# A hybrid layer on one core: where the row maxima of the attention are turned into the query tensor, and at which steps the side work of a group stands

## The chip, the cores and the metric

One core of a Trainium2 chip. The metric is device time of one execution in microseconds. Before the change the median of three runs is 1288.86 us (1288.56 to 1293.22).

The engines are named as in the profile: PE (TensorE, matrix products; PEld is its weight load), DVE (VectorE), ACT (ScalarE), POOL (GpSimd) and SP, which issues the transfers. Products land in PSUM, which DVE and ACT read; POOL works on SBUF alone.

## The reference

```python
x = L0_attn_a_x                                   # (4, 1024, 128) float32
x = x + attn_a(layernorm(x), ...)                 # a mixing stage
x = x + ffn(layernorm(x), router_w, w1, w2)       # 8 experts, top 2
x = x + attn_b(layernorm(x), Wq, bq, Wk, bk, Wv, bv, Wo, bo)
x = x + ffn(layernorm(x), router_w, w1, w2)

# attn_b, 16 heads of dimension 8, sequence 1024, batch 4
q = einsum('bse,hde->bhsd', x, Wq) + bq ; k, v likewise
w = softmax(einsum('bhsd,bhtd->bhst', q, k) / sqrt(8), axis=-1)
o = einsum('bhst,bhtd->bhsd', w, v)
return o.transpose.reshape(B, S, 128) @ Wo.T + bo
```

The change touches the code of `attn_b` alone.

## The kernel before

The attention works in 16 groups G = 4b + g: batch b, and four of its 16 heads (g = 0 to 3). A group has 16 steps. `scores` (L1267) computes, for one step, the scores of 128 keys against 512 queries for the four heads, transposed (keys on partitions), and ACT takes the exponential (L653). A softmax in this layout cannot find its row maxima on the way. So a first pass, one group ahead, computes the same scores with queries on partitions (`first_pass`, L1280), and DVE reduces them to maxima (`maxima`, L960): 2 reductions of 128x1024 elements a step. In the text, step k of group G is the step in which the exponentials of G and the maxima of G + 1 are made.

The maxima go into the queries as two further rows of the product's inner dimension, so that the exponential is taken of score minus maximum. After half a group's maxima (steps 7 and 15), `merge_maxima` on DVE joins the halves into `mxc` (L970); `minus_max` on POOL (L445 to L447) writes minus the maximum, split into a high part and a rest, into `MX`; PE transposes `MX` (`turn_maxima`, L1228, the task "turn"); ACT copies the result to SBUF as `turned` (L628); and POOL adds `turned` to the queries `Q` (`shift_queries`, L453). The turned half 0 of the next group is at step 11, half 1 at step 3 of its own group, ahead of the scores that need it at steps 0 and 8.

Two rings of PSUM banks tie the engines. The ring of ACT has three banks: four score blocks a step, and at most one side task of `act_task` ahead of the fourth: "proj" (a projection of 512 columns for the keys or queries of group G + 2, three products L1116 to L1118, taken by ACT L603, then split by POOL in two instructions, L433 and L436, called mask and add here), "v" (values), "rows", "ln", "turn". The ring of DVE has two slots of 1024 columns: two first-pass slots a step, and at most one task of `max_task` between them: "out" (a finished output block, turned by PE at L1233 and normalised by DVE at L976 and L978) and "wo" (the output projection, added by DVE at L986). PE may fill a slot only when DVE has taken the one two before it. The order of both rings and of each engine's instructions is written out by these two functions; nothing is scheduled at run time.

In every step PE runs: side task for ACT, half of the product with the values (L1296), the fourth score block, the first slot of the next step, its first score block, DVE's side task, the other half of the values product, a score block, the second slot, a score block. In groups with g = 0 or 1 and b < 3, DVE also normalises a block for the next batch at step 6 (`ln_norm`, four L705), and its transposes ("ln", L1026) come at step 10. In groups g = 0 with b > 0 the previous batch's "rows" come at steps 5 and 9 and "wo" at 13 and 14; in g = 3 with b < 3 "v" comes at 6 and 10. At step 1 and step 9 ACT copies a finished accumulator (`acc_out`, L642).

## Time and profile before

| what | value |
|---|---|
| median of three runs | 1288.86 us |
| lowest, highest | 1288.56, 1293.22 us |
| time of the profiled execution | 1293.22 us |
| its span, first to last instruction | 1291.4 us |
| mean granted PE clock | 0.96 |

The profiled execution is the slowest of the three; 1.8 us of it lie outside the span. The busy shares of the page are averages over the stages of the program. The loop with all five kinds of work runs from 364 to 1028 us of the span; the experts stages lie before 323 us and after about 1070 us. A timeline row begins with start and duration in microseconds, gives the engine, the line and the instruction, x and the number of instructions merged in it, and in brackets the idle time before it with what ended it.

### The profile page before, as it was taken

How to read it: one execution, taken by the hardware profiler on the slowest of the kernel's cores; microseconds unless marked ns; L12 is line 12 of the kernel's file. 1: busy time of each engine (PE TensorE's matmuls, PEld its weight loads, DVE VectorE, ACT ScalarE, POOL GpSimd, SP SyncE). 2: the span in 40 equal slices, each digit the busy share in tenths (PEclk: the TensorE clock that was granted, in tenths of full speed). 3: DMA queues.
4: the chain of work that ended last, by engine and by line, in shares of the span. 5: the costliest groups of instructions: out<-in, count | busy, mean ns of one | idle time of the engine just before them, and what ended most of it. 6: DMA issues, size and time to landing. Idle time of an engine off the chain costs nothing.

```text
span 1291.4 us, 25944 instructions
## 1 busy us (share of the span) xinstructions
PE 1201.4 (93%) x10003; PEld 737.2 (57%) x10003; DVE 1060.5 (82%) x2485; ACT 906.3 (70%) x1714; POOL 287.3 (22%) x328
## 2 busy tenths in 40 slices
PE   1779999998889999999999999999999999999998
PEld 0368999887434434444444444444444348899998
DVE  7668888887888898989898888988889816787886
ACT  1046556655158898888898888988888995656564
POOL 2032000003423333333332333332322100000000
PEclk9679999999569999999999999999999999999999
DMA  5100000000000000000000000000000000000000
GB/s 192 36 1 1 1 1 1 2 1 2 0 1 2 2 1 2 2 1 2 1 2 1 1 2 1 2 1 2 1 2 2 1 2 1 10 17 9 10 9 17
DMA packets 6137, 11.10 MB, mean 9 GB/s; under 512 B 1907, under 2 KB 3574, under 8 KB 5878
## 3 DMA queue, kind: packets, MB, share of 16 engines
q1 hardware_dynamic: 6014, 9.45, 2.2%
q8 instruction: 79, 1.29, 0.4%
q14 instruction: 44, 0.36, 0.1%
HBM read 7.28 MB, written 2.10 MB: 7 GB/s over the span
## 4 chain that ended last, share of the span: by engine, by line
PE 78%; DVE 13%; ACT 5%; issue 3%; DMA 1%; SPq 0%; DVEq 0%; ACTq 0%
PE acc L1296 17%; PE six L1127 17%; PE six L1267 10%; DVE mxp L960 8%; PE six L1116 6%; PE six L1118 6%; PE six L1117 6%; PE misc L1267 5%; ACT PB L653 3%; PE six L1280 2%; PE six L1233 1%; ACT SC L642 1%; PE six L1228 1%; DVE nt L670 1%; PE misc L1116 1%
## 5 line engine op out<-in xcount | busy, mean ns | idle before, releaser
L960 DVE TENSOR_REDUCE mxp<-six 128x2 f32<-128x1024 f32 x512 | 598.8, 1218 | 75.6 <-PE six L1280 73.6
L653 ACT ACTIVATE PB<-six 128x512 f32<-128x512 f32 x681 | 384.8, 599 | 60.8 <-PE six L1267 36.9
L1296 PE MATMUL acc<-PB,Vg 128*32 128x256 f32 x4096 | 328.2, 393 | 16.3 <-ACT SC L642 16.3
L1280 PE MATMUL six<-K,Q 32*128 32x512 f32 x1024 | 264.1, 519 | 14.5 <-DVE mxp L960 10.0
L1267 PE MATMUL six<-Q,K 32*128 32x512 f32 x681 | 272.2, 498 | 0.1
L1127 PEld LDWEIGHTS six<-w2s,PB 128*128 128x128 f32 x2048 | 246.9, 192 | 9.3
L1127 PE MATMUL six<-w2s,PB 128*128 128x128 f32 x2048 | 250.6, 276 | 0.0
L550 ACT ACTIVATE PB<-six 128x512 f32<-128x512 f32 x256 | 151.5, 599 | 141.1 <-PE six L1118 124.8
L653 ACT ACTIVATE PB<-misc 128x512 f32<-128x512 f32 x343 | 205.4, 599 | 23.2 <-PE six L1267 16.8
L1267 PEld LDWEIGHTS six<-Q,K 32*128 32x128 f32 x681 | 107.9, 183 | 143.0 <-ACT PB L653 74.5
L858 DVE SCALAR_TENSOR_TENSOR x<-six,wexp,x 128x128 f32<-128x128 f32 x512 | 143.8, 343 | 40.0 <-PE six L1127 38.3
L1267 PE MATMUL misc<-Q,K 32*128 32x512 f32 x343 | 170.9, 498 | 0.0
L1296 PEld LDWEIGHTS acc<-PB,Vg 128*32 128x32 f32 x4096 | 81.9, 108 | 142.5 <-issue 79.0
L903 DVE TENSOR_TENSOR PB<-PB 128x512 f32<-128x512 f32 x128 | 94.8, 740 | 42.2 <-ACT PB L550 38.1
L387 POOL TENSOR_TENSOR hTl<-VH,hTh 128x512 fp32r<-128x512 f32 x24 | 30.6, 1274 | 426.6 <-ACT hTh L516 426.6
L1280 PEld LDWEIGHTS six<-K,Q 32*128 32x128 f32 x1024 | 97.4, 189 | 32.5 <-DVE mxp L960 25.4
L1116 PE MATMUL six<-hTh,w1h 128*128 128x512 f32 x256 | 111.0, 434 | 0.0
L1267 PEld LDWEIGHTS misc<-Q,K 32*128 32x128 f32 x343 | 62.7, 183 | 71.5 <-ACT PB L653 35.1
L1118 PE MATMUL six<-hTl,w1h 128*128 128x512 f32 x256 | 101.7, 397 | 0.0
L1117 PE MATMUL six<-hTh,w1l 128*128 128x512 f32 x256 | 101.4, 396 | 0.0
L433 POOL TENSOR_TENSOR tr<-SC,cst 128x512 fp32r<-128x512 f32 x64 | 67.0, 1047 | 108.6 <-ACT SC L603 108.6
L555 ACT ACTIVATE PB<-PB 128x512 f32<-128x512 f32 x128 | 80.6, 630 | 4.0
(235 smaller groups left out, 1146.4 us busy)
## 6 DMA issues: line engine op xcount, KB each, us to landing
x<-in_x SPq DMA_DIRECT2D x4, 512.0 KB, 5.7
SC<-in_w_om SPq DMA_DIRECT2D x1, 2048.0 KB, 14.3
out<-x SPq DMA_DIRECT2D x8, 256.0 KB, 2.0
VH<-in_w SPq DMA_DIRECT2D x1, 1024.0 KB, 9.4
Vg<-in_wqs SPq DMA_DIRECT2D x1, 256.0 KB, 7.3
Vg<-in_wks SPq DMA_DIRECT2D x1, 256.0 KB, 6.6
cst<-in_cst SPq DMA_DIRECT2D x1, 81.5 KB, 3.5
nwb<-in_nw SPq DMA_DIRECT2D x1, 64.0 KB
```

The lines of the kernel that those rows point to most:

```text
L550: act.activation(relu_b[:, q % 4, :], big[:, q % 2, :], ACT.Relu).then_inc(G_("relu_done"), 1)
L653: act.activation(PB[:, s % 3, j, :], scores, ACT.Exp).then_inc(G_("act_taken"), 1)
L858: ins = dve.scalar_tensor_tensor(out=xt, in0=big[:, 2 + e % 2, i * D:(i + 1) * D], scalar=wexp[:, i * E + e:i * E + e + 1], in1=xt, op0=AL ...
L903: dve.tensor_tensor(sq_b[:, 2 * (e % 2), :], rl, rl, ALU.mult).then_inc(G_("sqv_done"), 1)
L960: dve.reduce_max(dst, taken_slot("max", s, i).rearrange("p (a n) -> p a n", a=2), AX.X).then_inc(G_("max_taken"), 1)
L1116: pe.matmul(dst, wh, hh, start=True, stop=False)
L1117: pe.matmul(dst, wl, hh, start=False, stop=False)
L1118: return pe.matmul(dst, wh, hl, start=False, stop=True)
L1127: ins = pe.matmul(big[:, 2 + e % 2, i * D:(i + 1) * D], sq_b[:, 2 * (e % 2) + c, i * P:(i + 1) * P], w2s[:, CH * e + c, :], start=(c == 0) ...
L1267: pe.matmul(bank, K[rows, G % NG, t * P:(t + 1) * P], Q[rows, G % NG, u * BLK:(u + 1) * BLK], start=True, stop=True).then_inc(G_("act_fill ...
L1280: ins = pe.matmul(slot[:, c * BLK:(c + 1) * BLK], Q[rows, G % NG, t * P:(t + 1) * P], K[rows, G % NG, th * BLK:(th + 1) * BLK], start=True ...
L1296: ins = pe.matmul(acc[RB * j:RB * (j + 1), n], Vg[:, G % 2, t, j, :], PB[:, s % 3, j, n], start=(t == 0 and half == 0), stop=(t == TPB - 1 ...
```

## The change

The chain of the maxima is moved. `minus_max` now runs on DVE right behind the last reduction of steps 7 and 15, as three linked instructions on 128x16 elements: join, minus (L931) and rest (L932); `merge_maxima`, the buffers `mxr` and `turned` and three semaphores are gone. The turned maxima take a slot of DVE's ring instead of a bank of ACT's, and DVE adds them to `Q` straight from PSUM (the task "turn" in `side_task`). POOL keeps only the splits, the values, the low parts and the bias.

The steps of the side tasks are new: "proj" at 4, 5, 6, 7 instead of 0, 4, 8, 12; "turn" at 2 and 11 instead of 3 and 11; "rows" at 3 and 8; "v" at 9 and 10; "wo" at 9 and 10; "ln" at 14. And PE fills DVE's side slot behind, no longer ahead of, the first half of the values product.

```diff
--- before.py
+++ after.py
@@ -64,19 +64,15 @@
 
     G, kk = divmod(s, STEPS)
     if G < 0:
-        return ("v", kk) if kk < 2 else ("proj", 1, kk - 2) if kk < 6 else ("turn", 0, 0) if kk == 11 else None
+        return ("v", kk) if kk < 2 else ("proj", 1, kk - 2) if kk < 6 else None
     b, g = divmod(G, NG)
-    if kk == 3:
-        return "turn", G, 1
-    if kk == 11 and G + 1 < GROUPS:
-        return "turn", G + 1, 0
-    if kk % 4 == 0 and G + 2 < GROUPS:
-        return "proj", G + 2, kk // 4
-    if g == 0 and b > 0 and kk in (5, 9):
+    if g == 0 and b > 0 and kk in (3, 8):
         return "rows", b - 1, kk // 8
-    if g == 3 and b < B - 1 and kk in (6, 10):
-        return "v", 2 * b + 2 + kk // 8
-    if g < 2 and b < B - 1 and kk == 10:
+    if kk in (4, 5, 6, 7) and G + 2 < GROUPS:
+        return "proj", G + 2, kk - 4
+    if g == 3 and b < B - 1 and kk in (9, 10):
+        return "v", 2 * b + 2 + kk - 9
+    if g < 2 and b < B - 1 and kk == 14:
         return "ln", 2, 2 * b + 2 + g
     if G == GROUPS - 1 and kk == 8:
         return "ln", 3, 0
@@ -87,14 +83,20 @@
 
     G, kk = divmod(s, STEPS)
     if G < 0:
-        return None
+        return ("turn", 0, 0) if kk == 11 else None
     b, g = divmod(G, NG)
+    if kk == 2:
+        return "turn", G, 1
+    if kk == 11 and G + 1 < GROUPS:
+        return "turn", G + 1, 0
     if kk == 12:
         return "out", 2 * G
-    if kk == 3 and G:
+    if g == 0 and b == 0:
+        return None
+    if kk == 3:
         return "out", 2 * G - 1
-    if g == 0 and b > 0 and kk in (13, 14):
-        return "wo", b - 1, kk - 13
+    if g == 0 and kk in (9, 10):
+        return "wo", b - 1, kk - 9
     return None
 
 
...
@@ -436,22 +433,6 @@
                 pl.tensor_tensor(dst, qf[:, task % 2, :], tr[:, task % 2, :].bitcast(F32), ALU.add
                                  ).then_inc(G_("qk_split"), 1)
 
-            link = Chain(pl, G_("pool_step"))
-
-            def minus_max(G, half):
-
-                pl.wait_ge(G_("mx_merged"), 2 * G + half + 1)
-                mh = MX.rearrange("p t (j r) -> p t j r", r=RB)
-                link(pl.tensor_scalar(mh[:, :, :, 24].bitcast(F32R), mxc[:], -1.0, None, ALU.mult))
-                link(pl.tensor_tensor(mxr[:], mxc[:], mh[:, :, :, 24], ALU.add))
-                pl.tensor_scalar(mh[:, :, :, 25], mxr[:], -1.0, None, ALU.mult).then_inc(G_("mx_ready"), 1)
-
-            def shift_queries(G, half):
-
-                pl.wait_ge(*act_taken("turn", G, half))
-                qh = Q[:, G % NG, half * BLK:(half + 1) * BLK]
-                pl.tensor_tensor(qh, turned[:], qh.bitcast(F32), ALU.add).then_inc(G_("q_shifted"), 1)
-
             low_part(2, 0)
             split_out(0, 0)
             low_part(2, 1)
@@ -462,41 +443,26 @@
             group_values(0)
             for t in range(4):
                 split_out(1, t)
-            minus_max(0, 0)
             pl.wait_ge(G_("cbb_ready"), 1)
             bias_block(0)
             bias_block(1)
-            shift_queries(0, 0)
-            minus_max(0, 1)
 
             for G in range(GROUPS):
                 b, g = divmod(G, NG)
-                if G + 2 < GROUPS:
-                    split_out(G + 2, 0)
                 if g < NG - 1:
                     if G:
                         pl.wait_ge(G_("pv_done"), STEPS * G)
                     group_values(g + 1)
-                shift_queries(G, 1)
                 if G + 2 < GROUPS:
-                    split_out(G + 2, 1)
-                if G + 1 < GROUPS:
-                    minus_max(G + 1, 0)
-                if G + 2 < GROUPS:
-                    split_out(G + 2, 2)
+                    for t in range(4):
+                        split_out(G + 2, t)
                 if g < 2 and b < B - 1:
                     low_part(2, 2 * b + 2 + g)
                     bias_block(2 * b + 2 + g)
-                if G + 1 < GROUPS:
-                    shift_queries(G + 1, 0)
-                if G + 2 < GROUPS:
-                    split_out(G + 2, 3)
                 if g == NG - 1 and b < B - 1:
                     pl.wait_ge(*act_taken("v", 2 * b + 3))
                     pl.wait_ge(G_("pv_done"), STEPS * G)
                     group_values(0)
-                if G + 1 < GROUPS:
-                    minus_max(G + 1, 1)
 
             low_part(3, 0)
             for n in range(1, NBLK):
@@ -622,10 +588,6 @@
                                    ).then_inc(G_("act_taken"), 1)
                 elif task[0] == "proj":
                     proj_out(*task[1:])
-                elif task[0] == "turn":
-                    if 2 * task[1] + task[2]:
-                        act.wait_ge(G_("q_shifted"), 2 * task[1] + task[2])
-                    act.activation(turned[:], taken_bank(*task), ACT.Copy).then_inc(G_("act_taken"), 1)
                 elif task[0] == "rows":
                     act.activation(oT2[:, task[2] * BLK:(task[2] + 1) * BLK], taken_bank(*task), ACT.Copy
                                    ).then_inc(G_("act_taken"), 1)
@@ -960,14 +922,15 @@
                 dve.reduce_max(dst, taken_slot("max", s, i).rearrange("p (a n) -> p a n", a=2),
                                AX.X).then_inc(G_("max_taken"), 1)
 
-            def merge_maxima(s, half):
-
-                n = 2 * (s // STEPS + 1) + half
+            def minus_max(s, half):
+
                 dve.wait_ge(*max_taken("max", s, 1))
-                if n:
-                    dve.wait_ge(G_("mx_ready"), n)
                 tq = slice(TPK * half, TPK * (half + 1))
-                dve.tensor_tensor(mxc[:], mxp[:, 0, tq], mxp[:, 1, tq], ALU.max).then_inc(G_("mx_merged"), 1)
+                link(dve.tensor_tensor(mxc[:], mxp[:, 0, tq], mxp[:, 1, tq], ALU.max))
+                mh = MX.rearrange("p t (j r) -> p t j r", r=RB)
+                link(dve.tensor_scalar(mh[:, :, :, 24].bitcast(F32R), mxc[:], -1.0, None, ALU.mult))
+                dve.scalar_tensor_tensor(out=mh[:, :, :, 25], in0=mxc[:], scalar=-1.0, in1=mh[:, :, :, 24],
+                                         op0=ALU.mult, op1=ALU.subtract).then_inc(G_("mx_ready"), 1)
 
             def normalise(i, turned):
 
@@ -989,11 +952,14 @@
                 task = max_task(s)
                 if task is None:
                     return
-                slot = taken_slot(*task)[:, 0:BLK]
-                if task[0] == "out":
-                    normalise(task[1], slot).then_inc(G_("max_taken"), 1)
+                turned = taken_slot(*task)[:, 0:BLK]
+                if task[0] == "turn":
+                    qh = Q[:, task[1] % NG, task[2] * BLK:(task[2] + 1) * BLK]
+                    dve.tensor_tensor(qh, turned, qh.bitcast(F32), ALU.add).then_inc(G_("max_taken"), 1)
+                elif task[0] == "out":
+                    normalise(task[1], turned).then_inc(G_("max_taken"), 1)
                 else:
-                    add_output(task[1], task[2], slot).then_inc(G_("max_taken"), 1)
+                    add_output(task[1], task[2], turned).then_inc(G_("max_taken"), 1)
 
             experts(0)
             dve.wait_ge(G_("mx_zeroed"), 1)
...
@@ -1262,7 +1228,7 @@
                 u, t = divmod(kk, TPB)
                 bank = free_bank("exp", s, j)
                 if j == 0 and t == 0:
-                    pe.wait_ge(G_("q_shifted"), 2 * G + u + 1)
+                    pe.wait_ge(*max_taken("turn", G, u))
                 rows = slice(RB * j, RB * (j + 1))
                 pe.matmul(bank, K[rows, G % NG, t * P:(t + 1) * P], Q[rows, G % NG, u * BLK:(u + 1) * BLK],
                           start=True, stop=True).then_inc(G_("act_filled"), 1)
@@ -1304,9 +1270,6 @@
                     return
                 if task[0] == "v":
                     values(task[1] % 2, free_bank(*task)).then_inc(G_("act_filled"), 1)
-                elif task[0] == "turn":
-                    pe.wait_ge(*mx_taken(*task[1:]))
-                    turn_maxima(free_bank(*task)).then_inc(G_("act_filled"), 1)
                 elif task[0] == "proj":
                     if task[2] in (0, 2) and task[1] % NG == 0:
                         pe.wait_ge(G_("hlo_ready"), NBLK + 2 * (task[1] // NG) + task[2] // 2 + 1)
@@ -1321,7 +1284,10 @@
                 task = max_task(s) if s < STEP1 else None
                 if task is None:
                     return
-                if task[0] == "out":
+                if task[0] == "turn":
+                    pe.wait_ge(G_("mx_ready"), 2 * task[1] + task[2] + 1)
+                    turn_maxima(free_slot(*task)).then_inc(G_("max_filled"), 1)
+                elif task[0] == "out":
                     pe.wait_ge(G_("acc_stored"), task[1] + 1)
                     turn_output(free_slot(*task)).then_inc(G_("max_filled"), 1)
                 else:
@@ -1344,9 +1310,9 @@
                     first_pass(s + 1, 0)
                 if 0 <= s + 1 < STEP1:
                     scores(s + 1, 0)
-                fill_for_max(s + 1)
                 if s > 0:
                     times_values(s - 1, 0)
+                fill_for_max(s + 1)
                 if 0 <= s + 1 < STEP1:
                     scores(s + 1, 1)
                 if s + 1 < STEP1 - STEPS:
```

On DVE, in a group with `ln_norm`, from the step before it to the second half's end. `six` is PSUM, `mxp` the maxima, `hb` the normalised block, `rc` and `SC` the output block. Before:

```order
L960 TENSOR_REDUCE mxp<-six 128x2 x7
L705 TENSOR_SCALAR hb<-x,mv,rs 128x128 x4
L960 TENSOR_REDUCE mxp<-six 128x2 x2
L970 TENSOR_TENSOR mxc<-mxp 128x16
L960 TENSOR_REDUCE mxp<-six 128x2 x9
```

and now:

```order
L922 TENSOR_REDUCE mxp<-six 128x2 x7
L667 TENSOR_SCALAR hb<-x,mv,rs 128x128 x4
L922 TENSOR_REDUCE mxp<-six 128x2 x2
L929 TENSOR_TENSOR mxc<-mxp 128x16
L931 TENSOR_SCALAR SC<-mxc 128x16
L932 SCALAR_TENSOR_TENSOR SC<-mxc,SC 128x16
L922 TENSOR_REDUCE mxp<-six 128x2 x7
L958 TENSOR_TENSOR Q<-six,Q 128x512
L922 TENSOR_REDUCE mxp<-six 128x2 x2
```

Two small instructions stand behind the join, and seven reductions later the addition to `Q`.

On POOL, over most of a group (`tr` and `qf`, printed as SC, belong to the split; `hTl` is the low part of a normalised block). Before:

```order
L433 TENSOR_TENSOR tr<-SC,cst 128x512
L436 TENSOR_TENSOR K<-SC,tr 128x512
L387 TENSOR_TENSOR hTl<-VH,hTh 128x512
L416 TENSOR_TENSOR x<-x,cbb 128x512
L453 TENSOR_TENSOR Q<-turned,Q 128x512
L433 TENSOR_TENSOR tr<-SC,cst 128x512
L436 TENSOR_TENSOR Q<-SC,tr 128x512
L445 TENSOR_SCALAR SC<-mxc 128x16
L446 TENSOR_TENSOR mxr<-mxc,SC 128x16
L447 TENSOR_SCALAR SC<-mxr 128x16
```

and now:

```order
L420 TENSOR_TENSOR Vg<-VH,cst 128x32x8
L430 TENSOR_TENSOR tr<-SC,cst 128x512
L433 TENSOR_TENSOR K<-SC,tr 128x512
L430 TENSOR_TENSOR tr<-SC,cst 128x512
L433 TENSOR_TENSOR Q<-SC,tr 128x512
L430 TENSOR_TENSOR tr<-SC,cst 128x512
L433 TENSOR_TENSOR K<-SC,tr 128x512
L430 TENSOR_TENSOR tr<-SC,cst 128x512
L433 TENSOR_TENSOR Q<-SC,tr 128x512
L384 TENSOR_TENSOR hTl<-VH,hTh 128x512
L413 TENSOR_TENSOR x<-x,cbb 128x512
```

The four splits of a group stand in a row.

On PE, a piece of steps 2 and 3 of a group in the middle (`acc` is the accumulator of the values product, `SC` under `cst` the block that is transposed). Before:

```order
L1280 MATMUL six<-K,Q 128x512 x2
L1267 MATMUL six<-Q,K 128x512
L1233 MATMUL six<-cst,SC 128x128 x4
L1296 MATMUL acc<-PB,Vg 32x256 x4
L1267 MATMUL six<-Q,K 128x512
L1280 MATMUL six<-K,Q 128x512 x2
L1267 MATMUL misc<-Q,K 128x512
L1228 MATMUL six<-cst,SC 128x128 x4
L1296 MATMUL acc<-PB,Vg 32x256 x4
```

and now:

```order
L1262 MATMUL acc<-PB,Vg 32x256 x4
L1199 MATMUL six<-cst,SC 128x128 x4
L1233 MATMUL six<-Q,K 128x512
L1246 MATMUL six<-K,Q 128x512 x2
L1233 MATMUL misc<-Q,K 128x512
L1262 MATMUL acc<-PB,Vg 32x256 x4
```

The turned output stands behind the values product and the turned maxima are a step earlier, in the other ring.

## Rows read from the trace of the kernel before

**Rows 1.** The page's first part

```profile
PE 1201.4 (93%) x10003; PEld 737.2 (57%) x10003; DVE 1060.5 (82%) x2485; ACT 906.3 (70%) x1714; POOL 287.3 (22%) x328
```

**Rows 2.** Waits, 364:1028 (total us, times, longest us)

```profile
DVE mxp L960 <- PE six L1280: 69.2, 145, 1.2
...
PE six L1233 <- DVE mxp L960: 4.5, 15, 0.7
```

**Rows 3.** Windows (busy and count: PE, PEld, DVE, ACT, POOL; PEclk; DMA)

```profile
377.00:1028.00 651.00, 625.73 (x6207) 269.60 (x6206) 580.11 (x610) 574.75 (x1081) 210.40 (x253) 1.00 0.01 1
```

**Rows 4.** Timeline of VectorE, plain group G = 6

```profile
634.75 2.35 DVE L960 TENSOR_REDUCE mxp<-six 128x2 f32<-128x1024 f32 x2
...
649.08 6.88 DVE L960 TENSOR_REDUCE mxp<-six 128x2 f32<-128x1024 f32 x6 [0.78 <-PE six L1280]
655.99 0.17 DVE L970 TENSOR_TENSOR mxc<-mxp 128x16 f32<-128x16 f32 x1
656.08 2.35 DVE L960 TENSOR_REDUCE mxp<-six 128x2 f32<-128x1024 f32 x2
...
666.48 1.23 DVE L960 TENSOR_REDUCE mxp<-six 128x2 f32<-128x1024 f32 x1 [0.40 <-PE six L1280]
...
668.30 1.23 DVE L960 TENSOR_REDUCE mxp<-six 128x2 f32<-128x1024 f32 x1
...
677.23 1.22 DVE L960 TENSOR_REDUCE mxp<-six 128x2 f32<-128x1024 f32 x1
```

**Rows 5.** Timeline of PE, first-pass blocks of G = 5, steps 4 to 6

```profile
601.15 0.50 PE L1280 MATMUL six<-K,Q 32*128 32x512 f32 x2
...
604.28 0.50 PE L1280 MATMUL six<-K,Q 32*128 32x512 f32 x2
...
606.46 0.50 PE L1280 MATMUL six<-K,Q 32*128 32x512 f32 x2
```

**Rows 6.** Timeline of PE, G = 6, steps 2 and 3

```profile
640.12 0.64 PE L1296 MATMUL acc<-PB,Vg 128*32 128x256 f32 x8 [0.57 <-ACT SC L642]
...
642.64 0.63 PE L1233 MATMUL six<-cst,SC 128*128 128x128 f32 x4 [0.28 <-DVE mxp L960]
```

**Rows 7.** Timeline of VectorE, G = 5

```profile
590.52 2.35 DVE L960 TENSOR_REDUCE mxp<-six 128x2 f32<-128x1024 f32 x2
...
609.39 1.11 DVE L705 TENSOR_SCALAR hb<-x,mv,rs 128x128 f32<-128x128 f32 x4
610.41 2.35 DVE L960 TENSOR_REDUCE mxp<-six 128x2 f32<-128x1024 f32 x2
```

**Rows 8.** Timeline, VectorE and POOL, G = 5, step 4

```profile
601.72 2.36 DVE L960 TENSOR_REDUCE mxp<-six 128x2 f32<-128x1024 f32 x2 [0.37 <-PE six L1280]
...
604.64 1.04 POOL L433 TENSOR_TENSOR tr<-SC,cst 128x512 fp32r<-128x512 f32 x1 [1.63 <-ACT SC L603]
...
605.76 1.28 POOL L436 TENSOR_TENSOR Q<-SC,tr 128x512 fp32r<-128x512 f32 x1
```

**Rows 9.** Timeline of VectorE and POOL, first experts stage

```profile
316.86 0.17 DVE L668 TENSOR_SCALAR rs<-rs 128x4 int32<-128x4 int32 x1
316.86 1.29 POOL L436 TENSOR_TENSOR K<-SC,tr 128x512 fp32r<-128x512 f32 x1
317.06 1.11 DVE L670 TENSOR_TENSOR nt<-rs 128x4 f32<-128x4 f32 x1
318.12 1.03 POOL L433 TENSOR_TENSOR tr<-SC,cst 128x512 fp32r<-128x512 f32 x1
318.21 0.96 DVE L671 SCALAR_TENSOR_TENSOR nt<-nt,ve 128x4 f32<-128x4 f32 x1
```

**Rows 10.** Line 986 on VectorE, ns min/median/max

```profile
L986 DVE TENSOR_TENSOR x<-six,x x6: 680/686/692, 582.4 to 942.5; 128x512 f32<-128x512 f32 x6
```

**Rows 11.** Timeline of VectorE, G = 14

```profile
989.65 8.03 DVE L960 TENSOR_REDUCE mxp<-six 128x2 f32<-128x1024 f32 x7
...
1028.69 0.18 DVE L970 TENSOR_TENSOR mxc<-mxp 128x16 f32<-128x16 f32 x1
```

8 lines of the change are left out of this document (2 added, 6 removed).

## The prediction

> **What bounds the kernel now.** I read the page's busy shares, then the waits of the attention loop, then timelines of single groups. The page has PE busy for 93% and DVE for 82% of the span [rows 1]: the reader is to see two engines near their limit, and an average that does not say which one ends a step. In the loop the waits go both ways. DVE waits 69.2 us for first-pass slots; PE waits for DVE's reductions too, 4.5 us in 15 waits ahead of the turned outputs alone [rows 2]. So PE sets the pace more often, and DVE has about 4.6 us of idle time in each of the 15 groups. The granted clock is full from 377 us on [rows 3].
>
> The timelines give the price of a step. Seven merged reductions take 8.03 us [rows 11], of which the last lasts 1.22 [rows 4], so their pitch is 6.81 / 6 = 1.135 and DVE's step 2.27. PE's bare step is 606.46 - 604.28 = 2.18 (below 2.17), with a projection 604.28 - 601.15 = 3.13 [rows 5]. Hence bare steps are DVE's by 0.1 and projection steps PE's by 0.86. Other PE prices: 0.63 for four transposes, with 0.28 of wait for DVE's slot ahead of the output's at step 3, and 0.57 of wait for the accumulator copy at steps 1 and 9 [rows 6]. A task between two reductions makes 668.30 - 666.48 = 1.82 out of 1.13 [rows 4]; that is 0.69, though its own two instructions are shorter, because PE refills the slot only when the reduction before is finished. The same 1.82 against a full step of 2.27 says how far PE can run ahead of DVE: 0.45.
>
> A plain group (G = 2, 6, 10, 13) lasts 677.23 - 634.75 = 42.48 us [rows 4]. I check the prices by walking it: each step costs the larger of DVE's price and PE's less the lead PE has saved, and the lead grows by the difference up to 0.45. That gives 2.68, 2.74, 2.27, 3.64, 3.13, 2.27, 2.27, 2.47, 2.68, 2.74, 2.27, 2.73, 3.76, 2.27, 2.27, 2.47, in all 42.66. The walk is 0.2 too long; only differences of two walks are used.
>
> **The change, part by part.** *The maxima's chain on DVE.* The join costs DVE 656.08 - 649.08 less six pitches, 6.81, or 0.19 [rows 4]; I use 0.20. Two linked instructions of this size start 0.20 apart [rows 9], so the three cost 0.64 with the wait for the last result: 0.44 more, twice a group. The addition to `Q` has the form of the output addition, 0.69 [rows 10], and sits in the ring like "out", so 0.69 of DVE's step, twice a group. I bound it by 0.6 (overlap with the next reduction) and, if POOL held it up, 1.3 more, the length of a POOL addition [rows 8]. In all DVE gets 2.26 us a group. What goes are ACT's copies and POOL's four instructions a half. ACT's bank ring then has a side task less, but PE makes the same four transposes, and POOL waits more than it works, so I give nothing for them (if a copy of ACT did end a step, 0.6 a half would come back). The new waits hold nothing up: behind PE's "turn" stand DVE's next slot and three score blocks, but the maxima are ready more than two steps before.
>
> *The projections in a row.* Steps 4 to 7 become PE's, 3.13 each. The lead is spent once instead of three times, and DVE is idle 0.86 in each.
>
> *PE's order at "out".* The 0.28 wait goes; 4.5 us in all [rows 2]. But the step is now DVE's, 2.27 + 0.69 = 2.96, against 2.80 for PE.
>
> Walk of the new plain group, steps 0 to 15: 2.27, 2.29, 2.96, 2.96, 2.84, 3.13, 3.13, 3.13, 2.27, 2.64, 2.27, 2.96, 2.96, 2.27, 2.27, 2.91. Sum 43.26, so +0.6. The same for g = 3, since its two "v" lie on bare steps in both kernels, and for G = 12, whose "rows" and "wo" do too. In G = 3 DVE also has statistics and a chain of 11 linked small instructions at steps 8 and 10, 2.2 us for the chain at 0.20 each [rows 9]; the projection that covered part of it at step 8 is gone. Between 0 and 2.2 I put 1.2.
>
> In the six groups with `ln_norm` the reductions pause from 609.39 to 610.41, 1.02 us, at a bare step, and the group lasts 634.75 - 590.52 = 44.23, 1.75 over a plain one [rows 4, 7]. Now `ln_norm` is in a projection step, where 0.86 of it is free, and the transposes are ahead of step 15, where DVE is the slower one: I put 0.5 for both. So 0.6 - 1.25 = -0.65 each.
>
> G = 14 has no projections and is DVE's: 16 x 2.27 + 4 x 0.69 + 2 x 0.64 = 40.4, against 1028.69 + 0.09 - 989.65, or 39.1 [rows 11]: +1.3. The lead-in group before G = 0 gets the two 0.44, and little for its addition, as PE's transposes already made that wait: +1.0.
>
> Sum without anything else: 7 x 0.6 (plain and g = 3) + 0.6 (G = 12) + 1.2 - 6 x 0.65 + 1.3 + 1.0 = +4.4 us.
>
> *What DVE now meets on POOL.* DVE's own small instructions can be held by POOL: at 317.06 a 128x4 instruction that takes 0.17 a moment before takes 1.11, until POOL's instruction of 316.86 ends; POOL starts its next one at 318.12, and the next DVE instruction, at 318.21, is held 0.96 more [rows 9]. In the loop before, the joins and `ln_norm` never met a split. Now look at a projection step, counted from PE's first slot at 601.15 [rows 5]. DVE's pair of reductions starts at +0.57 and ends at +2.93, the mask starts at +3.49 and lasts 1.04, the add starts at +4.61 and ends at +5.89 [rows 8]. At step 7 of a plain group the chain starts 0.03 behind the reductions, as the join does at 655.99 [rows 4], so at +2.96, 3.16 and 3.36, just ahead of the mask, and just behind the add of the projection before, which ends at 5.89 - 3.13 = +2.76. It fits with 0.13 to spare. At step 6 the four instructions of `ln_norm`, 1.02 / 4 = 0.255 apart, start 1.13 behind the second reduction's start at +1.70, so at +2.83, 3.09, 3.34 and 3.60: the fourth is behind the mask and waits until +4.53, about 1.0. DVE enters step 7 late by that; its chain starts at +4.0 instead of 2.96, in the middle of the next mask, and as at 318.21 the second link then falls behind the add, which ends at +5.89. The chain ends near +6.2, and the first reduction of step 8, ready at 3.13 + 0.57 = +3.7, starts there, 2.4 late, of which the accumulator copy at step 9 hides 0.4. So 2.0 in each of six groups, 12 us. If POOL yields between DVE's back-to-back instructions it is 0; if the low part and bias that POOL now does near step 15 also hit, it is 1.3 more each. I take 12.
>
> The Trainium skill (SBUF — State Buffer, Who interferes with whom) has the port pair that the two engines share as an exclusive lock which the first to issue keeps for its whole instruction, and it says that a DVE instruction with at most one SBUF input, outside the two-port modes, does not contend. By that rule the addition to `Q`, with one input in PSUM, stays at its 0.69 and the upper bound of 1.3 falls away, while the chain and `ln_norm` are open to the lock; the trace agrees for the second, with 1.11 and 0.96 for instructions of 0.17.
>
> **Sum.** 4.4 + 12 = +16.4 us on a span of 1291.4, so 1307.8 and with the 1.8 outside it 1309.6 for an execution like the profiled one. That one was 4.4 over the median; for the median I say 1288.9 + 16.4, or 1305.
>
> **The rivals.** *The split instructions are missed.* DVE keeps its place between the mask and the fourth `ln_norm` instruction, and only the walks count: 1293.3. For it speaks the small margin (+3.60 against +3.49); against it, that at 318.12 POOL took the gap at once.
> *Faster: PE stays the bound everywhere.* DVE's new 2.26 a group disappears in its idle 4.6. The place is the lead: if PE can be a full slot (1.13) ahead instead of 0.45, bare steps cost 2.17 and not 2.27, and what is left is the 4.5 us at "out" and, in six groups, 1.75 - 0.63 of `ln_norm`, 6.7 us: 1277.7. It decides at a lead above about 0.9. Against it: PE waits for DVE today in bare steps already [rows 2].
> *Nothing is absorbed.* All of 2.26 in 15.5 groups lies on the path, 35 us: 1324. For it, that DVE's idle time is all at projection steps while most of the new work is elsewhere; against it, that the lead is refilled by each of these pauses.
>
> **How the numbers follow.** Forecast 0.46, split instructions missed 0.27, faster 0.15, nothing absorbed 0.12. About 0.5%, or 6.4 us, is what can be told from no change. Slower: the forecast but for 0.02 (0.44), nothing absorbed (0.12), and 0.03 of split instructions missed, 0.59. Faster: that rival but for 0.01, 0.14. Same: 0.27. The range of 1285 to 1317 holds the first two with a spare 1.3 x 6 us upwards and the errors of the walks (0.4 a group) below; its own range for the forecast is 1298 to 1317.
>
> **What would show it.** In the profile after: DVE's busy time up by 30 to 45 us with its wait for first-pass slots in the loop down from 69 to 45 or less; reductions idle at steps 4 to 7 only; `ln_norm`'s longest instruction and the chain's longest at 1.0 to 1.3 us, with a POOL split beside them, and medians of 0.17 for the chain's three; plain groups at 43.1, groups 1, 5 and 9 at 45.6. If the longest chain instruction is 0.3 us, the 12 us fall. If plain groups are at 42 or under, the lead is larger than I take it. A granted clock below 1 anywhere between 377 and 1028 us would spoil all of it.

## The result, and the profile after

| | before | after |
|---|---|---|
| median | 1289.19 us (4 runs) | 1322.17 us (4 runs) |
| lowest of the runs | 1288.56 | 1317.66 |
| profiled execution | 1293.22 | 1321.59 |
| its span | 1291.4 | 1319.8 |

The change makes the kernel slower: ratio 1.0254, with a 95% interval of 1.0218 to 1.029. One of the four executions of the changed kernel took 3084.69 us, for a reason that nothing here shows; it is left out of the ratio but not out of the median, which is 1320.83 us without it. Forecast were 1305 us, in a range of 1285 to 1317, and slower as the likeliest case. So the sign came out, the size did not: +33 us where +16 were forecast, and above the range.

The first part of the page of the changed kernel, and its row of the granted clock in 40 slices:

```profile
PE 1229.8 (93%) x10003; PEld 745.4 (56%) x10003; DVE 1105.8 (84%) x2581; ACT 893.5 (68%) x1682; POOL 223.7 (17%) x200
...
PEclk9789999998578899999799999999999999999999
```

Against [rows 1], DVE works 45.3 us more, ACT and POOL less. PE has the same 10003 products and is 28.4 us longer busy, so some products take longer. A slice is 33 us. The slices 13 and 14 stand at 8 and slice 20 at 7, inside the loop, and say where to look. Windows of the attention loop (busy and count of PE, PEld, DVE, ACT, POOL; then PEclk; DMA):

```profile
377.00:390.30 13.30, 11.96 (x106) 5.00 (x106) 11.94 (x15) 11.23 (x21) 9.37 (x8) 1.00 0.01 2
390.30:404.00 13.70, 13.61 (x89) 4.51 (x90) 10.22 (x9) 7.67 (x14) 0.00 (x0) 0.50 0.00 1
...
441.50:451.80 10.30, 10.22 (x76) 3.34 (x68) 7.85 (x8) 6.30 (x12) 0.00 (x0) 0.50 0.01 2
451.80:629.30 177.50, 170.07 (x1624) 74.19 (x1624) 164.45 (x201) 148.15 (x277) 44.77 (x40) 1.00 0.01 1
629.30:642.90 13.60, 13.52 (x88) 4.42 (x89) 10.12 (x9) 7.67 (x14) 0.00 (x0) 0.50 0.00 1
642.90:1056.00 413.10, 399.75 (x3878) 173.15 (x3877) 380.18 (x418) 349.66 (x654) 87.49 (x79) 1.00 0.01 1
```

Before, the clock was full from 377 us to the end of the loop [rows 3]. Now there are three stretches, 37.6 us together, in which PE runs at the lower of its two levels, 1.2 instead of 2.4 GHz. The prediction said of this that it would spoil all of it, and had no price for it.

What stands ahead of the third stretch, on DVE, POOL and PE, steps 6 to 8 of group 5:

```profile
621.86 1.83 DVE L667 TENSOR_SCALAR hb<-x,mv,rs 128x128 f32<-128x128 f32 x4
...
622.51 1.10 POOL L430 TENSOR_TENSOR tr<-SC,cst 128x512 fp32r<-128x512 f32 x1 [0.73 <-ACT SC L569]
...
623.61 2.34 DVE L922 TENSOR_REDUCE mxp<-six 128x2 f32<-128x1024 f32 x2
...
625.64 1.04 POOL L430 TENSOR_TENSOR tr<-SC,cst 128x512 fp32r<-128x512 f32 x1 [0.67 <-ACT SC L569]
...
625.99 0.72 DVE L929 TENSOR_TENSOR mxc<-mxp 128x16 f32<-128x16 f32 x1
...
626.74 0.18 DVE L931 TENSOR_SCALAR SC<-mxc 128x16 fp32r<-128x16 f32 x1
626.76 1.30 POOL L433 TENSOR_TENSOR Q<-SC,tr 128x512 fp32r<-128x512 f32 x1
...
626.96 1.14 DVE L932 SCALAR_TENSOR_TENSOR SC<-mxc,SC 128x16 f32<-128x16 f32 x1
628.02 3.47 DVE L922 TENSOR_REDUCE mxp<-six 128x2 f32<-128x1024 f32 x3
629.28 0.80 PE L1246 MATMUL six<-K,Q 32*128 32x512 f32 x2 [1.34 <-DVE mxp L922]
```

This is the meeting that the prediction worked out: the four `ln_norm` take 1.83 us where they took 1.11 in a bare step [rows 7] and end with POOL's mask; the join L929 takes 0.72 and ends with the next mask at 626.68; the rest L932 takes 1.14 instead of 0.19 and ends with POOL's add at 628.06. The next reduction enters late. What the prediction did not follow any further is the last row: PE waits 1.34 us for the slot, and when it starts again, at 629.28, its pair of products takes 0.80 instead of 0.50, because the clock falls at this very moment. Groups 0 and 1 show the same, with 1.35 us of idle PE up to 390.3 and 1.32 up to 440.7; the second of these is 0.8 us ahead of its low stretch. Group 9 has the same 1.34 us of idle time and no fall. In groups 4 and 8 DVE is held just as long, but PE has the "rows" of step 8 to do, and is idle for only 0.61 and 0.62 us.

A group is taken here from its first reduction to that of the next. Lengths in the two profiled executions, G = -1 to 14:

| G | -1 | 0 | 1 | 2 | 3 | 4 | 5 | 6 | 7 | 8 | 9 | 10 | 11 | 12 | 13 | 14 | sum |
|---|---|---|---|---|---|---|---|---|---|---|---|---|---|---|---|---|---|
| before | 40.6 | 46.1 | 44.1 | 42.5 | 45.8 | 47.7 | 44.2 | 42.5 | 44.7 | 47.7 | 44.2 | 42.5 | 44.7 | 46.2 | 42.5 | 38.9 | 705.0 |
| after | 42.5 | 51.6 | 49.0 | 43.5 | 47.2 | 48.9 | 50.3 | 43.5 | 45.7 | 48.9 | 45.9 | 43.5 | 45.6 | 47.0 | 43.4 | 39.7 | 736.4 |

The loop is 31.4 us longer; the other stages of this execution happen to be 3.0 shorter. Groups 1, 5 and 9 have the same work and the same holds. G = 9 has no low clock and grows by 1.7; G = 1 and 5 grow by 4.9 and 6.1. In both kernels the loop also begins at the lower clock, which ends 12.5 us into group 0 before, at 376.7, and 10.6 us into it after, at 373.3. By the steps of groups 0 and 1 that costs about 2.0 us before and 1.3 after.

Waits in the loop of the changed kernel, as in [rows 2] (total us, times, longest us):

```profile
DVE mxp L922 <- PE six L1246: 44.3, 72, 1.2
...
PE six L1246 <- DVE mxp L922: 10.3, 17, 1.3
```

DVE waits 44.3 us for PE instead of 69.2. PE's wait ahead of the turned output [rows 2, 6] has no row any more, and PE now waits for DVE in the first pass. That makes two questions: what did the three low stretches and the holds cost, and what is the rest.

### The profile page after: what moved, and what is told of

It reads as the page before. It is cut to its first block, busy times and chain, and to the rows that moved or that the text cites. A ratio compares the mean times of both kernels' runs of the same rounds, so it can differ in the third digit from the quotient of the medians.

```text
span 1319.8 us, 25818 instructions
## 1 busy us (share of the span) xinstructions
PE 1229.8 (93%) x10003; PEld 745.4 (56%) x10003; DVE 1105.8 (84%) x2581; ACT 893.5 (68%) x1682; POOL 223.7 (17%) x200
## 4 chain that ended last, share of the span: by engine, by line
PE 73%; DVE 21%; ACT 4%; issue 2%; DMA 0%; SPq 0%; DVEq 0%
PE six L1093 17%; PE acc L1262 15%; DVE mxp L922 13%; PE six L1233 8%; PE six L1082 6%; PE six L1084 5%; PE six L1083 5%; PE misc L1233 4%; PE six L1246 3%; ACT PB L615 2%; PE six L1194 2%; PE six L1199 1%; ACT SC L604 1%; DVE hb L667 1%; DVE SC L932 1%
## 5 line engine op out<-in xcount | busy, mean ns | idle before, releaser
L1262 PE MATMUL acc<-PB,Vg 128*32 128x256 f32 x4096 | 336.4, 401 | 14.2 <-ACT SC L604 13.9
L1246 PE MATMUL six<-K,Q 32*128 32x512 f32 x1024 | 270.1, 529 | 23.3 <-DVE mxp L922 18.4
L1233 PE MATMUL six<-Q,K 32*128 32x512 f32 x682 | 283.1, 509 | 0.0
L1233 PEld LDWEIGHTS six<-Q,K 32*128 32x128 f32 x682 | 112.5, 187 | 134.0 <-issue 73.0
L1233 PE MATMUL misc<-Q,K 32*128 32x512 f32 x342 | 174.1, 509 | 0.0
L1246 PEld LDWEIGHTS six<-K,Q 32*128 32x128 f32 x1024 | 99.8, 193 | 51.7 <-DVE mxp L922 45.1
```

Of the source, the lines that this page charges most:

```text
L1233: pe.matmul(bank, K[rows, G % NG, t * P:(t + 1) * P], Q[rows, G % NG, u * BLK:(u + 1) * BLK], start=True, stop=True).then_inc(G_("act_fill ...
L1246: ins = pe.matmul(slot[:, c * BLK:(c + 1) * BLK], Q[rows, G % NG, t * P:(t + 1) * P], K[rows, G % NG, th * BLK:(th + 1) * BLK], start=True ...
L1262: ins = pe.matmul(acc[RB * j:RB * (j + 1), n], Vg[:, G % 2, t, j, :], PB[:, s % 3, j, n], start=(t == 0 and half == 0), stop=(t == TPB - 1 ...
```

## The experiments

All times are medians, with the ratio to the kernel before on the same chip. "Loop" is the sum of the 16 groups in the profiled execution.

| run | what it is | median us | ratio, interval | loop | G = 6 | G = 5 |
|---|---|---|---|---|---|---|
| before | | 1289.19 | | 705.0 | 42.5 | 44.2 |
| after | | 1322.17 | 1.0254 [1.0218, 1.029] | 736.4 | 43.5 | 50.3 |
| e1 | after, `ln_norm` at step 10 | 1311.37 | 1.0135 [1.0084, 1.0187] | 726.8 | 43.5 | 45.1 |
| e2 | after, with the steps of before | 1298.74 | 1.0042 [1.0009, 1.0076] | 708.1 | 42.7 | 43.8 |
| e3 | before, with the steps of after | 1290.13 | 0.9964 [0.9937, 0.9992] | 703.6 | 42.9 | 43.8 |
| e4 | before, with PE's order of after | 1288.99 | 0.9965 [0.9941, 0.9988] | 701.3 | 42.4 | 44.0 |
| e5 | after, `ln_norm` at step 13 | 1305.66 | 1.0136 [1.0098, 1.0175] | 719.6 | 43.5 | 44.4 |
| e6 | before, one reduction more in six groups | 1298.01 | 1.0056 [1.0039, 1.0073] | 709.7 | 42.3 | 45.4 |
| e7 | before, two more | 1314.25 | 1.0207 [1.0151, 1.0264] | 726.5 | 43.0 | 48.9 |
| e8 | before, PE's order, "ln" at 14, `ln_norm` at 7 | 1285.70 | 0.9961 [0.9947, 0.9975] | 699.2 | 42.5 | 43.4 |
| e9 | e5, with the projections elsewhere | 1295.72 | 1.0022 [1.0005, 1.0039] | 708.7 | 42.6 | 43.8 |

### e1: `ln_norm` away from the splits

```diff
-                if 0 <= G < GROUPS - NG and g < 2 and kk == 6:
+                if 0 <= G < GROUPS - NG and g < 2 and kk == 10:
                     ln_norm(2, 2 * b + 2 + g)
```

> The changed kernel, but ln_norm stands at step 10, where POOL has no split, instead of step 6. Theory A (DVE's small instructions are held by POOL's splits, the hold makes PE idle, and the granted clock falls behind the longest idle): the chain's and ln_norm's longest instructions are under 0.4 us at these places, the granted clock is 1.00 through the attention loop, groups with ln_norm fall from 45.9 to 50.3 us to about 45, and the time from 1322 to about 1306. Theory B (all added DVE work is on the path, ports and clock are beside it): DVE does as much as before and now at a bare step, so 1322 or a little more.

Measured: 1311.37 us, 11 us below the changed kernel. The holds at step 7 are gone and G = 5 is 45.1 instead of 50.3. But step 10 of G = 4 and 8 now carries `ln_norm` beside "wo", and takes 4.94 us; PE waits 0.88 there, and the profiled execution still has three short low stretches of 3.4 us, near 538, 585 and 770. The last two follow the idle times of 0.88. The first begins 1.5 us after PE was idle for 1.25 at step 10 of G = 3, behind DVE's chain of small instructions there; the changed kernel has the same idle time of 1.25 at 541.95, with no fall. So taking `ln_norm` away from the splits gives back 11 us, but this run moved one difficulty to another place. e5 asks the question again.

### e2: the chain on DVE, with the steps of before

```diff
-    if g == 0 and b > 0 and kk in (3, 8):
+    if kk % 4 == 0 and G + 2 < GROUPS:
+        return "proj", G + 2, kk // 4
+    if g == 0 and b > 0 and kk in (5, 9):
         return "rows", b - 1, kk // 8
-    if kk in (4, 5, 6, 7) and G + 2 < GROUPS:
-        return "proj", G + 2, kk - 4
...
-    if g == 0 and kk in (9, 10):
+    if g == 0 and kk in (13, 14):
```

"v" and "ln" are back at their steps too; the chain, the turned maxima on DVE's ring and PE's order are those of the changed kernel.

> One part alone: the maxima's chain on DVE and the order at PE as in the changed kernel, but projections, values, rows, ln and wo at the steps of the kernel before (turn at 2 and 11). Theory A: splits are spread and meet neither chain nor ln_norm, clock 1.00, plain groups 43.3 us, 1300 to 1305. Theory B: DVE gets the same 2.26 us a group, so 1320 to 1324.

Measured: 1298.74 us, +3.1 us in the loop. The profiled execution is a long one of its ten (1304.46), and most of that lies behind the loop, in the last of these windows:

```profile
377.00:1030.00 653.00, 632.69 (x6208) 273.68 (x6211) 605.51 (x698) 560.49 (x1053) 150.28 (x136) 1.00 0.01 1
...
525.60:529.00 3.40, 3.40 (x24) 2.25 (x20) 3.26 (x8) 1.61 (x4) 0.00 (x0) 0.50 0.00 0
...
1055.00:1079.00 24.00, 24.00 (x151) 7.56 (x148) 0.55 (x2) 13.18 (x25) 0.00 (x0) 0.51 0.00 1
```

The first window prints a mean of 1.00, which hides one low stretch of 3.4 us, the second. It begins 0.7 us after PE waited for DVE behind the statistics at step 8 of group 3:

```profile
524.88 0.50 PE L1246 MATMUL six<-K,Q 32*128 32x512 f32 x2 [1.41 <-DVE mxp L922]
```

One small instruction of these statistics, at 522.53, takes 1.03 us beside POOL's add. The chain and `ln_norm` are held nowhere, and the low stretch has no cost that the steps show (steps 9 and 10 of the group take 2.27 and 4.43 us, as before). All of DVE's additional work, 2.26 us a group, is in this kernel. Its plain group is 42.7 us long, 0.3 over the 42.4 of e4, which has PE's order without the chain; over the whole loop the chain by itself, against e4, is 708.1 - 701.3 = 6.8. Why so little shows in the timeline at a group's end, DVE and the projection of PE's next step:

```profile
635.21 0.17 DVE L929 TENSOR_TENSOR mxc<-mxp 128x16 f32<-128x16 f32 x1
...
635.42 0.18 DVE L931 TENSOR_SCALAR SC<-mxc 128x16 fp32r<-128x16 f32 x1
...
635.64 0.19 DVE L932 SCALAR_TENSOR_TENSOR SC<-mxc,SC 128x16 f32<-128x16 f32 x1
635.74 4.62 DVE L922 TENSOR_REDUCE mxp<-six 128x2 f32<-128x1024 f32 x4
635.99 0.47 PE L1082 MATMUL misc<-hTh,wkh 128*128 128x512 f32 x1
```

While the chain runs, PE has the projection of step 0 to do, 0.95 us that DVE waits for anyway. Steps 0 and 8, each behind a chain, have a projection in the steps of before. That refutes "nothing is absorbed" as a mechanism, since the same work on DVE costs 6.8 us here, 3.1 with what PE's order gives back, and not 35.

### e3: the steps alone

```diff
-    if kk % 4 == 0 and G + 2 < GROUPS:
-        return "proj", G + 2, kk // 4
...
+    if kk in (4, 5, 6, 7) and G + 2 < GROUPS:
+        return "proj", G + 2, kk - 4
+    if g == 3 and b < B - 1 and kk in (9, 10):
+        return "v", 2 * b + 2 + kk - 9
+    if g < 2 and b < B - 1 and kk == 14:
```

The chain stays on POOL and ACT, with "turn" at 3 and 11; "rows" are at 2 and 8, and POOL's order follows the table.

> The other part alone: projections at 4 to 7, v and wo at 9 and 10, ln at 14, rows at 2 and 8, with the maxima's chain on POOL and ACT as before. Theory A: plain groups 42.7 us; ln_norm at step 6 is still held by the split, and the join at step 7 once, so groups with ln_norm cost 1 to 2 us more than a plain one and a fall of the clock is possible: 1288 to 1298. Theory B: no DVE work is added, so 1289 within 3 us.

Measured: 1290.13 us, -1.4 us in the loop. POOL holds DVE here as well (timeline of DVE and POOL, group 5):

```profile
607.35 1.83 DVE L699 TENSOR_SCALAR hb<-x,mv,rs 128x128 f32<-128x128 f32 x4
...
607.99 1.10 POOL L433 TENSOR_TENSOR tr<-SC,cst 128x512 fp32r<-128x512 f32 x1 [0.73 <-ACT SC L597]
...
611.12 1.04 POOL L433 TENSOR_TENSOR tr<-SC,cst 128x512 fp32r<-128x512 f32 x1 [0.67 <-ACT SC L597]
611.47 0.72 DVE L964 TENSOR_TENSOR mxc<-mxp 128x16 f32<-128x16 f32 x1
612.12 3.47 DVE L954 TENSOR_REDUCE mxp<-six 128x2 f32<-128x1024 f32 x3
```

`ln_norm` and the join are held as in the changed kernel, in all six groups, and PE is idle for no more than 0.5 us in any of them. DVE would be idle 0.8 in each of these steps, and holds of 0.7 and 0.55 find room there. A group with `ln_norm` is 0.9 us over a plain one, as in e8 below, where neither instruction is held. What the changed kernel has in addition is the third hold, of an instruction that only the chain has, 0.95 us, and the 0.44 of the two further links: steps 6 and 7 of a group together take 7.04 us here and 8.44 in its group 9. Neither part of the change is slow by itself: +3.1 and -1.4. The two together cost 29.7 more than their sum.

### e4: PE's order alone

```diff
-                fill_for_max(s + 1)
                 if s > 0:
                     times_values(s - 1, 0)
+                fill_for_max(s + 1)
```

> The kernel before, with only PE's order at DVE's side slot changed (half of the values product ahead of it). Theory A: the 4.5 us of PE's waits ahead of the turned outputs go, 1285. Theory B says nothing of it; if DVE is the bound it is 1289.

Measured: ratio 0.9965 [0.9941, 0.9988], -3.7 us in the loop. Of these 1.2 are in group 0, where the low clock happened to end sooner (9.0 us into the group, not 12.5); about 2.5 are the order's. PE's wait ahead of the turned output falls from 4.5 us in 15 waits [rows 2] to one of 0.2:

```profile
PE six L1233 <- DVE mxp L960: 0.2, 1, 0.2
```

### e5: `ln_norm` at a step with room on both sides

As e1, with `kk == 13`.

> The changed kernel with ln_norm at step 13, where neither POOL's splits nor wo stand, instead of step 6. The run with ln_norm at 10 had it beside wo in two groups, which lasted 49.9 us. Theory A (a hold by POOL, and behind it a fall of the clock): no long L929 or L932 at step 7, groups with ln_norm 45 us (g = 1) and 48 us (g = 0), no half-clock stretch in the loop after the first 20 us, 1303 to 1308. Theory B (added DVE work on the path): 1311 as with ln_norm at 10, or more.

Measured: 1305.66 us, 719.6 in the loop, 16.8 below the changed kernel. Two windows, the beginning of group 0 and the rest of the loop, and three groups of DVE's instructions:

```profile
363.50:380.70 17.20, 16.74 (x94) 6.13 (x91) 12.53 (x12) 10.31 (x19) 0.71 (x1) 0.50 0.00 0
...
382.00:1040.00 658.00, 636.03 (x6168) 275.73 (x6167) 602.88 (x695) 560.38 (x1046) 151.91 (x137) 1.00 0.01 1
```

```profile
L667 DVE TENSOR_SCALAR hb<-x,mv,rs 128x128 f32<-128x128 f32 x24 | 6.6, 342 | 0.0
L932 DVE SCALAR_TENSOR_TENSOR SC<-mxc,SC 128x16 f32<-128x16 f32 x29 | 5.6, 192 | 1.0
...
L929 DVE TENSOR_TENSOR mxc<-mxp 128x16 f32<-128x16 f32 x29 | 5.1, 175 | 1.0
```

And the same three of the changed kernel:

```profile
L932 DVE SCALAR_TENSOR_TENSOR SC<-mxc,SC 128x16 f32<-128x16 f32 x29 | 11.2, 386 | 1.0
L667 DVE TENSOR_SCALAR hb<-x,mv,rs 128x128 f32<-128x128 f32 x24 | 11.0, 523 | 0.0
L929 DVE TENSOR_TENSOR mxc<-mxp 128x16 f32<-128x16 f32 x29 | 10.3, 357 | 1.0
```

The holds were 5.6, 4.4 and 5.2 us, 15.2 on DVE, and are gone; the chain stands in the same steps among the same splits, but starts right behind the reductions and so misses them. Behind 380.7 no low stretch is left in this execution, though PE is idle for 1.25 us at 534.98, in group 3. One of the four executions took 1314.24 us at a mean clock of 0.952, so a fall may still come.

Group by group this divides the 16.8. Where the changed kernel kept its clock, e5 is better by 1.4 (G = 9: 45.9 against 44.5) or 0.9 (G = 4 and 8, before rounding): the holds, for six groups about 4 x 1.4 + 2 x 0.9 = 7.4. Where it fell, the surplus over G = 9 is 3.1 in G = 1 (49.0 - 45.9) and 4.4 in G = 5. In G = 0, steps 8 to 15 take 25.3 us, against 20.8 in G = 9: 4.5. So the three falls cost 12.0 us in this execution. Taken together that is more than 16.8, because e5 has a loss of its own: its low clock ahead of the loop lasts 17.2 us into group 0 (the first window) instead of 10.6, and steps 2 to 4 there take 2.7 us more (12.93 against 10.27). The sum is 7.4 + 12.0 - 2.7, or 16.7.

That leaves 14.6 of the 31.4 us, with no hold and, behind 380.7, a full clock. By G = 0 against G = 1, e5's longer low clock is 3.9 of its loop, where before it was 2.0; so about 12.7 belong to the chain and its new steps.

### e6 and e7: a longer pause alone

The kernel before, in which DVE reduces the second slot of step 13 once or twice more, into a buffer that nobody reads, in the six groups with `ln_norm`. Nothing is left out.

```diff
+                if i and s % STEPS == 13 and 0 <= s // STEPS < GROUPS - NG and s // STEPS % NG < 2:
+                    for r in range(1):    # e7: range(2)
+                        dve.reduce_max(spare[:, 2 * (s // STEPS) + r], slot, AX.X)
```

> The kernel before with one more reduction of the same slot (1.13 us) ahead of the release of the second slot at step 13, in the six groups that have ln_norm; nothing else differs, POOL's work is untouched. If the clock falls when PE is idle for long, one extra reduction leaves PE idle for some 0.6 us and the clock stays: 1289 plus 3 to 6 us. If the fall had to do with POOL or with the ports, no fall either.

> The same with two more reductions (2.27 us) at these six places. If a long idle time of PE alone makes the clock fall, PE sits idle for 1.5 us or more six times, and half-clock stretches of 10 us or so appear in the loop at some of the six, each 3 to 4 us: 1289 plus 10 for the pauses plus 5 to 20. If the fall needs POOL's holds or the row of projections, the clock stays at 1.00 and the time is 1299.

Measured: e6 1298.01 us, e7 1314.25. First a row of e6, PE behind a longer pause, and its window over the loop:

```profile
587.16 1.13 PE L1248 MATMUL six<-woT,SC 128*128 128x128 f32 x8 [1.40 <-DVE mxp L965]
```

```profile
377.00:1034.00 657.00, 628.09 (x6211) 270.81 (x6203) 587.28 (x616) 575.82 (x1082) 210.64 (x253) 1.00 0.01 1
```

Then the same instruction of e7, and two of its windows:

```profile
591.91 2.05 PE L1248 MATMUL six<-woT,SC 128*128 128x128 f32 x8 [2.53 <-DVE mxp L965]
```

```profile
591.90:605.50 13.60, 13.59 (x83) 5.45 (x83) 7.99 (x8) 6.11 (x11) 1.15 (x4) 0.52 0.01 2
646.00:649.40 3.40, 3.40 (x28) 0.92 (x27) 3.00 (x3) 2.01 (x4) 0.00 (x0) 0.52 0.00 0
```

One more reduction, 1.22 us on DVE, makes a group about 1.1 longer (G = 5: 45.4 against 44.2), 4.7 in the loop, and the clock stays full, though PE was idle for 1.4 us twice. Two more give 21.5. In e7 the six groups grow by 2.2, 2.6, 5.5, 4.7, 3.5 and 2.4 us, and the end of G = 4's low stretch lies in G = 5. The first and the last have no low stretch, behind idle times of 1.57 and 1.58; the four others do, behind 1.58, 2.5, 1.57 and 2.5. So a pause of DVE alone, without any POOL in it, brings the clock down, and the fall costs more than the pause: against the steps of before, the stretches of 3.4 us cost 0.9 to 1.4 us each and the one of 13.7 costs 5.2, where the pause itself is 2.3; and the length of PE's idle time does not decide alone whether it falls. Why 1.57 does it at 644.8 and not at 407.8 stays open.

### e8: two parts of the change, and `ln_norm` at step 7

The kernel before with PE's order of e4, `ln_norm` at step 7, behind the join, and its transposes "ln" at 14, with POOL's low part and bias moved to there.

```diff
-    if g < 2 and b < B - 1 and kk == 10:
+    if g < 2 and b < B - 1 and kk == 14:
...
-                if 0 <= G < GROUPS - NG and g < 2 and kk == 6:
+                if 0 <= G < GROUPS - NG and g < 2 and kk == 7:
```

> A version meant to beat both: the kernel before with PE's order of the changed kernel at DVE's side slot, ln_norm at step 7 (behind the join, ahead of the projection step 8, which hides it) and ln at 14. Theory A: groups with ln_norm 43.0 to 43.3 instead of 44.2, clock 1.00, 1283 to 1286. If ln_norm is hidden by nothing at step 7: 1289.

Measured: 1285.70 us, ratio 0.9961 [0.9947, 0.9975], 0.4% under the kernel before, and G = 5 is 43.4 us. The place of `ln_norm` is new in this run and no part of the change: it stands directly ahead of a step with a projection and meets no split (timeline of DVE):

```profile
608.50 0.17 DVE L970 TENSOR_TENSOR mxc<-mxp 128x16 f32<-128x16 f32 x1
608.59 1.15 DVE L705 TENSOR_SCALAR hb<-x,mv,rs 128x128 f32<-128x128 f32 x4
```

It then takes 0.9 us over a plain group, where before it was 1.7.

### e9: a projection behind each chain

e5, with the projections where DVE's chain has just made it late, at steps 0, 1, 8 and 9, and the tasks that stood there elsewhere.

```diff
-    if g == 0 and b > 0 and kk in (3, 8):
-        return "rows", b - 1, kk // 8
-    if kk in (4, 5, 6, 7) and G + 2 < GROUPS:
-        return "proj", G + 2, kk - 4
-    if g == 3 and b < B - 1 and kk in (9, 10):
+    if g == 0 and b > 0 and kk in (3, 5):
+        return "rows", b - 1, kk // 5
+    if kk in (0, 1, 8, 9) and G + 2 < GROUPS:
+        return "proj", G + 2, kk % 8 + kk // 8 * 2
+    if g == 3 and b < B - 1 and kk in (10, 12):
...
-    if g == 0 and kk in (9, 10):
+    if g == 0 and kk in (10, 14):
```

> The kernel with ln_norm at 13, and the four projections at steps 0, 1, 8 and 9, so that one stands directly behind each of DVE's chains (which are at the ends of steps 7 and 15), instead of 4 to 7; rows at 3 and 5, v at 10 and 12, wo at 10 and 14 make room. DVE and PE do the same work. Theory C (a projection directly behind DVE's chain hides it; at 4 to 7 nothing does): plain groups fall from 43.5 to 42.6 to 43.0 us, the sum of groups from 719.6 to about 710, the time from 1306 to 1296. If the place of the projections does not matter once holds and clock are gone: plain groups 43.5 and 1306.

Measured: 1295.72 us, ratio 1.0022 [1.0005, 1.0039], and 708.7 in the loop: 10.9 of the 14.6 us are back, although this execution has a low stretch of 6.8 us at 532, in G = 3, behind 1.39 us of idle PE. Step 12 of that group takes 6.47 us, 2.5 more than in G = 7. Without that, and without the low clock at the start (2.8 us here, 3.9 in e5, 2.0 before, each G = 0 against G = 1), e9 would be 0.4 us over before and e5 12.7. This is an estimate from these groups. The timeline of DVE in a plain group of the changed kernel, from step 7 on:

```profile
673.17 2.36 DVE L922 TENSOR_REDUCE mxp<-six 128x2 f32<-128x1024 f32 x2 [0.84 <-PE six L1246]
675.57 0.17 DVE L929 TENSOR_TENSOR mxc<-mxp 128x16 f32<-128x16 f32 x1
...
676.31 5.75 DVE L922 TENSOR_REDUCE mxp<-six 128x2 f32<-128x1024 f32 x5
```

And of e9 at the same place:

```profile
679.30 0.17 DVE L929 TENSOR_TENSOR mxc<-mxp 128x16 f32<-128x16 f32 x1
...
679.83 4.61 DVE L922 TENSOR_REDUCE mxp<-six 128x2 f32<-128x1024 f32 x4
685.10 1.23 DVE L922 TENSOR_REDUCE mxp<-six 128x2 f32<-128x1024 f32 x1 [0.66 <-PE six L1246]
```

In the changed kernel DVE is idle 0.84 ahead of the chain, waiting for a projection, and behind it come bare steps in which DVE is the slower engine: the chain's 0.64 is added in full. In e9 the idle time comes behind the chain, and takes it up. The plain group falls from 43.5 to 42.6.

## Why the prediction was wrong

**What bounds the loop, and the prices.** These held. The steps of a plain group after, measured at its first reductions (G = 2), are 2.27, 2.26, 3.00, 2.95, 3.10, 3.13, 3.19, 3.13, 2.27, 2.26, 2.62, 2.95, 2.95, 2.26, 2.26, 2.91, together 43.5; the walk gave 43.26. Thirteen steps agree within 0.06, steps 9 and 10 differ by 0.38 and 0.35 in opposite directions, and the missing time is in step 4, 3.10 for 2.84. The walk let PE save its lead of 0.45 during DVE's pauses at steps 2 and 3 and spend it at step 4; there was next to none. So the plain group came to +1.0, not +0.6, which in the six groups 2, 6, 7, 10, 11 and 13 is 2.5 us. The addition to `Q` was priced by its form at 0.69 and takes 0.690 in the mean:

```profile
L958 DVE TENSOR_TENSOR Q<-six,Q 128x512 fp32r<-128x512 f32 x30 | 20.7, 690 | 3.7 <-PE six L1194 3.1
```

The upper bound of 1.3 more did not come. But in the changed kernel none of the 32 additions runs beside an instruction of POOL, so it does not test the bound. e9 does, where 14 of them run beside one or two of POOL's, this one among them, and all take 0.69:

```profile
778.47 1.28 POOL L433 TENSOR_TENSOR K<-SC,tr 128x512 fp32r<-128x512 f32 x1
...
778.74 0.69 DVE L958 TENSOR_TENSOR Q<-six,Q 128x512 fp32r<-128x512 f32 x1 [0.34 <-PE six L1194]
```

The Trainium skill (SBUF — State Buffer, Who interferes with whom) says that an instruction of DVE with at most one input in SBUF, outside the two-port modes, does not contend with POOL, and e9's trace agrees, with 0.69 us.

**The lead-in and the groups apart.** G = -1 came to +1.9 for +1.0 and G = 12 to +0.8 for +0.6, both too low in the forecast; G = 3 came to +1.3 for +1.8 (its 0.6 and the 1.2 for its small instructions) and G = 14 to +0.8 for +1.3, both too high.

**POOL holds DVE.** This step held closely: the fourth `ln_norm` is held, the chain then meets the next mask and add, in six groups of six, and G = 9, where nothing else comes in, is 45.9 us for a forecast 45.6. It is 2.4 over a plain group, where the sum had 2.5 (0.5 and 2.0). The held links are the first and the third, not the second. The hold near step 15 that was named as a bound came too: L929 takes 0.60 at 652.31 beside POOL's bias, which started at 651.59, and between 0.45 and 0.62 there in all six groups. That is at most 0.45 more than its 0.17, and not 1.3.

**The step that failed: what PE does when it waits.** The sum ended with DVE's delay. The late entry into step 8 makes PE idle for 1.3 us in four of the six groups, longer than its waits for DVE before (0.7, [rows 2]), and in three of these four the clock fell as PE went on, or 0.8 us later. The prediction named a low clock only as what would spoil it. It should have been a term: three times 3.1 to 4.5, 12.0 us in the profiled execution. Without it the time would be in the range, since 1322.17 - 12.0 is 1310.2. e5 takes the holds away and the low stretches go with them; e7 makes them in the kernel before by a pause alone. The Trainium skill (TensorE: Matmul & The Clock Gate, A second HAM failure mode: psum-queue depth-cycling) describes something like it in another kernel, in bf16 with products of 512 columns: it cycles through PSUM banks, and frequent short idle times of PE between groups of matmuls make the clock go down and up. The trace agrees in kind, with 1.34 us of idle and 13.6 us at 0.50. With what a fall cost here, 4.0 us in the mean, a rival in which each of the four idle times of 1.3 us brings the clock down would have stood at about 1305 + 16 = 1321, by an estimate.

**The second term that was mis-sized: where the projections go.** The prediction had the four projections in a row as a small gain or loss, and spoke of DVE's work as absorbed or not. It is a matter of place. e2 and e9, with a projection directly behind each half's chain, are 3.1 and 3.7 us over before in the loop; e5, without, is 14.6 over. All three have in them what PE's order gives, about 2.5 by e4. The walk did contain this for a plain group, but compared after with before (+0.6), and never with the same change under another table; so the 2.26 us a group looked cheap by themselves and the steps harmless. In the walk the one lead of 0.45 was also too small where DVE's pause stands ahead of a projection: step 0 of e2 takes 2.26 us, while PE's price is 3.13, so 0.87 is taken up there.

**The account.** Of the 31.4 us in the loop, about 12.0 are the three falls of the clock, 7.4 the holds, and 12.7 the chain with its new steps, nearly all of which go when the projections stand behind the chain (e9); 0.7 come back because the low clock ahead of the loop ended sooner. The forecast had nothing for the clock, 12 for the holds, and 4.4 for the chain and the steps. Its holds are not directly comparable: its 2.0 a group is counted against an `ln_norm` already moved into a projection step at a gain of 1.25, and e5 has no such gain.

**The rivals.** "The split instructions are missed" is refuted by the 1.83 and 1.14 of L667 and L932. "Faster, PE stays the bound" is refuted by bare steps of 2.26 to 2.27 and plain groups of 43.5. "Nothing is absorbed" gave 1324, two off the median, and is still wrong: the same work costs 6.8 us in e2. A number that comes out says nothing of its mechanism. Of what the trace was to show, DVE's busy time (+45.3), its wait (44.3), the longest link (1.14) and medians near 0.18 came out. That reductions would be idle at steps 4 to 7 only did not: 28.5 of the 44.3 us are there, and 6.7 at step 10, where PE has waited for the accumulator copy.

## What to carry to other kernels

Where two engines take turns as the late one, put the work that is new on one of them directly ahead of the other's long step, so that the idle time comes behind it. A delay that is worth 1 or 2 us by itself is to be followed until PE runs again: if it makes PE idle for longer than anything in the trace so far, a low clock is a term of the sum with its own chance. And edits that come together are worth trying apart: here the chain with PE's order costs 0.4%, the new steps alone cost nothing (they gain up to 0.4%), and both together cost 2.5%.

## What the runs showed of the chip

In the changed kernel three stretches at the lower clock begin as PE goes on, or 0.8 us later, after 1.32 to 1.35 us of idle time; a fourth such time, 1.34 us at 817.8, has none, as its products of 0.50 us show, nor has one of 1.25 us at 541.95:

```profile
817.76 0.50 PE L1246 MATMUL six<-K,Q 32*128 32x512 f32 x2 [1.34 <-DVE mxp L922]
```

Idle times of 0.88 (e1, twice), 1.25 (e1), 1.39 (e9), 1.41 (e2) and 1.57 to 2.5 (e7, four) had a low stretch behind them; 1.25 (e5), 1.4 (e6, twice) and 1.57 (e7, twice) had none. The stretches in the loop were 3.4, 6.8, 10.3 or 13.7 us long. One of 3.4 cost between nothing that can be seen (e2) and 1.4 us (e7), one of 13.7 cost 4.4 to 5.2. What else than the idle time decides was not found. How much of it an execution gets differs: 20 executions of the changed kernel took 1316.7 to 1330.7 us, with mean clocks from 0.958 down to 0.942. The kernel before differs too, 1289.4 to 1301.2 us in 25 executions on the chip of e1 to e4, with 0.970 down to 0.951.

In all six groups POOL starts an instruction while a series of DVE's that are linked or back to back is under way, and the next one of the series ends only with it: 1.07 us for the fourth of `ln_norm` and 1.14 for what takes 0.19. The join, which starts while POOL's mask is running, takes 0.72 us for 0.17. The twelve instructions held at steps 6 and 7 in e3 cost nothing that can be seen, as DVE would have been idle there.
